# Attention's step in four ticks, one for each PSUM bank of four heads

## The edit

The step gets four ticks, one per bank g. In tick g the exponentials of bank g are made, and turned, split and attended behind each other from tick to tick, so that these run over from one step into the next (bank 3 is turned, and banks 2 and 3 are attended, in step t + 1). The scores are made for two banks at a time: banks 2 and 3 of block t in the second tick of step t, banks 0 and 1 of block t + 1 in its fourth. Transposes of the inputs and the q and k projections come a step earlier than before, the second norm's transpose, the logits and the routing a step later, the rank and the scatter too; the value projection stays a step ahead. The probabilities have one buffer in place of two. The banks of PSUM are dealt anew, with one bank for the transposed inputs and for q and k. The steps go to NB + 3 in place of NB + 2. GpSimd's and the queue's orders follow. No arithmetic is added or taken away.

ScalarE's order in a step is now: exponentials of bank 0, high parts of the turned bank 3 of the block before, of the transposed output and of the weight chunk; exponentials 1, high parts of turned bank 0, of the second norm, of q and k; exponentials 2, turned bank 1, values, the router's exponential; exponentials 3, turned bank 2, transposed inputs. VectorE's is: low parts of turned bank 2 (block before), maxima 1, low parts of the transposed output and of the weight chunk; turned bank 3 (block before), the second norm's low part, maxima 2, low parts of q and k; the normalized output of the block before, turned bank 0, maxima 3, logits, values, the residual and its statistics; turned bank 1, transposed inputs, maxima 0 of the next block, routing.

```diff
         mx = two("mx", [P, NH])
-        p = two("p", [P, NH, P])
-
-        bias32, bias_l = (p[i][0:2, 0:4 * D // P, :].rearrange("r h k -> r (h k)") for i in range(2))
...
-        t0, t1, m0, m1 = (ps[:, i, :] for i in range(4, 8))
-        t0v = t0.rearrange("p (n k) -> p n k", n=4)
-        qk_ps = m0.rearrange("p (n k) -> p n k", n=4)
-        av_ps = m0[:, 0:NH * VW].rearrange("p (h w) -> p h w", h=NH)
-        v_ps, o_ps = m1[:, 0:D], m1[:, 0:D]
-        ot_ps = m1[:, D:2 * D].rearrange("p (n k) -> p n k", n=KB)
-        xnt_ps = t1[:, 0:D].rearrange("p (n k) -> p n k", n=KB)
-        logit_ps = t1[:, D:D + E]
-        rank_ps = t1[:, D + E:D + 2 * E]
+        av_ps = ps[:, 4, 0:NH * VW].rearrange("p (h w) -> p h w", h=NH)
+        rank_ps = logit_ps = ps[:, 5, 0:E]
+        xnt_ps = ps[:, 5, 0:D].rearrange("p (n k) -> p n k", n=KB)
+        ot_ps = ps[:, 6, 0:D].rearrange("p (n k) -> p n k", n=KB)
+        v_ps, o_ps = ps[:, 6, 0:D], ps[:, 5, 0:D]
+        turn_ps = qk_ps = ps[:, 7, :].rearrange("p (n k) -> p n k", n=4)
...
-        FIRST, LO, HI, LAST = -2, 6, 30, NB + 2
+        FIRST, LO, HI, LAST = -2, 6, 28, NB + 3
...
-                if g == 0:
-                    wait(act, pt_mm, GRP * (b - 1))
+                wait(act, pt_mm, GRP * (b - 1) + g + 1)
                 for i in range(4):
                     n = 4 * g + i
-                    ins = act.activation(p[par][:, n, :], ps[:, g, i * P:(i + 1) * P], ACT.Exp, bias=mx[par][:, n:n + 1])
+                    ins = act.activation(p[:, n, :], ps[:, g, i * P:(i + 1) * P], ACT.Exp, bias=mx[par][:, n:n + 1])
...
+                if g == 0:
+                    wait(pe, on_ready, b)
+                    pe.wait_ge(v_ready, b + 1)
...
+            def score(b, pair, par):
+                if pair[0] == 0:
+                    pe.wait_ge(qk_ready, b + 1)
+                wait(pe, pt_ready, GRP * (b - 1) + pair[1] + 1)
+                for d in range(KB):
+                    for i, j in ((0, 0), (0, 1), (1, 0)):
+                        for g in pair:
+                            r = slice(32 * g, 32 * g + 32)
+                            ins = pe.matmul(ps[:, g, D * d:D * d + D], q[par][i][r, d, :],
+                                            km[par][j][r, d, :, :].rearrange("p i k -> p (i k)"),
+                                            start=(i == j), stop=(i == 1))
+                            if d == KB - 1 and i == 1:
+                                ins.then_inc(s_mm, 1)
...
             def step(t, par):
-                b = t
+                o = 1 - par
+                b = t - 4
+                if live(b, NB):
+                    pe.wait_ge(route_ready, b + 1)
+                    wait(pe, x2_ready, t - 2 if live(t - 3, NB) else NB)
+                    pe.matmul(rank_ps, before[:], mask[par][:], start=True, stop=False)
+                    pe.matmul(rank_ps, ones[:], msum[par][:], start=False, stop=True).then_inc(rank_mm, 1)
+                if live(t - 1, NB):
+                    turn(t - 1, 3)
+                    attend(t - 1, 2, o)
+                if isinstance(t, int) and t == FIRST + 1:
+                    pe.wait_ge(attn_w_ready, 1)
+                b = t + 1
                 if live(b, NB):
                     pe.wait_ge(acts_ready, b + 1)
...
+                b = t - 3
+                if live(b, NB):
+                    pe.wait_ge(xn2_ready, b + 1)
+                    if live(t - 4, NB):
+                        pe.wait_ge(pos_self, 3 * (t - 4) + 1)
+                    for k in range(KB):
+                        ins = pe.transpose(xnt_ps[:, k, :], xn2[o][:, k * P:(k + 1) * P], ident[:])
+                    ins.then_inc(xnt_mm, 1)
+
+                if live(t, NB):
+                    turn(t, 0)
+                if live(t - 1, NB):
+                    attend(t - 1, 3, o)
+                if live(t, NB):
+                    score(t, (2, 3), par)
+                b = t + 1
+                if live(b, NB):
+                    wait(pe, ot_ready, t - 1)
+                    for k in range(KB):
+                        three(pe, v_ps, parts(acts[o], KB + k), parts(wa, WV, k), k == 0, False)
+                    pe.matmul(v_ps, ones[:], bias[:, WV, :], start=False, stop=True).then_inc(v_mm, 1)
+                b = t - 3
+                if live(b, NB):
+                    pe.wait_ge(xnt_ready, b + 1)
+                    for k in range(KB):
+                        ins = three(pe, logit_ps, [xnt[o][:, i, k, :] for i in range(2)], parts(wg_hl, k),
+                                    k == 0, k == KB - 1)
+                    ins.then_inc(lr_mm, 1)
+
+                if live(t, NB):
+                    turn(t, 1)
+                    attend(t, 0, par)
+                b = t + 2
+                if live(b, NB):
+                    pe.wait_ge(xn_ready, b + 1)
+                    pe.wait_ge(in_loaded[par], 32 * half(b, par) + 32)
+                    wait(pe, qk_ready, b)
+                    for k in range(KB):
+                        pe.transpose(turn_ps[:, k, :], xn[par][:, k * P:(k + 1) * P], ident[:])
+                    for k in range(KB):
+                        ins = pe.transpose(turn_ps[:, KB + k, :], cs[par][:, k * P:(k + 1) * P], ident[:])
+                    ins.then_inc(acts_mm, 1)
+                b = t - 2
+                if live(b, NB):
+                    pe.wait_ge(ot_ready, b + 1)
+                    wait(pe, lr_ready, b)
+                    for k in range(KB):
+                        three(pe, o_ps, parts(ot, k), parts(wa, WO, k), k == 0, False)
+                    pe.matmul(o_ps, ones[:], bias[:, WO, :], start=False, stop=True).then_inc(oproj_mm, 1)
+
+                if live(t, NB):
+                    turn(t, 2)
+                    attend(t, 1, par)
+                if live(t + 1, NB):
+                    score(t + 1, (0, 1), o)
                 b = t - 1
-                    for g in range(GRP):
-                        turn(b, g, 1 - par)
-                b = t - 2
-                if live(b, NB):
-                        wait(pe, x2_ready, b)
+                    wait(pe, v_ready, b + 3 if live(b + 2, NB) else NB)
...
-                for pair in (range(GRP),):
-                    b = t - 1
-                    if live(b, NB):
-                        if live(t, NB):
-                            pe.wait_ge(qk_ready, t + 1)
-                        for g in pair:
-                            attend(b, g, 1 - par)
-                    b = t
-                    if live(b, NB):
-                        pe.wait_ge(qk_ready, b + 1)
-
-                        wait(pe, pt_ready, GRP * (b - 1) + pair[-1] + 1)
-                        for d in range(KB):
-                            for i, j in ((0, 0), (0, 1), (1, 0)):
-                                for g in pair:
-                                    r = slice(32 * g, 32 * g + 32)
-                                    ins = pe.matmul(ps[:, g, D * d:D * d + D], q[par][i][r, d, :],
-                                                    km[par][j][r, d, :, :].rearrange("p i k -> p (i k)"),
-                                                    start=(i == j), stop=(i == 1))
-                                    if d == KB - 1 and i == 1:
-                                        ins.then_inc(s_mm, 1)
...
-                b = t - 2
-                if live(b, NB):
-                    pe.wait_ge(xn2_ready, b + 1)
-                    for k in range(KB):
-                        ins = pe.transpose(xnt_ps[:, k, :], xn2[par][:, k * P:(k + 1) * P], ident[:])
-                    ins.then_inc(xnt_mm, 1)
```

More of the change, by code:

```diff
@@ L184, in attention @@
         mx = two("mx", [P, NH])
-        p = two("p", [P, NH, P])
-        bias32, bias_l = (p[i][0:2, 0:4 * D // P, :].rearrange("r h k -> r (h k)") for i in range(2))
+        p = buf("p", [P, NH, P])
+        bias32, bias_l = (p[0:2, i * 4 * D // P:(i + 1) * 4 * D // P, :].rearrange("r h k -> r (h k)") for i in range(2))
         bias_h = v["w1_hl"][0][0:2, 0:8 * D].bitcast(F16)
@@ L265, in step @@
                 if live(b, NB):
-                    wait(sp, xn_ready, b - 1)
+                    sp.wait_ge(attn_w_ready, 1)
+                    wait(sp, w_split[par], half(b, par))
+                    sp.dma_start(chunk_sb(stage[par][:], par), chunk_dram(b, par)).then_inc(w_staged[par], 16)
+                b = t - 3
+                if live(b, NB):
+                    wait(sp, xnt_ready, b + 1)
+                    sp.dma_start(v["xnt_dram"][bass.ds(b * P, P), :],
+                                 xnt[1 - par][:].rearrange("p i n k -> p (i n k)")).then_inc(xnt_stored[1 - par], 16)
+                b = t + 4
+                if live(b, NB):
                     wait(sp, acts_mm, b - 1)
@@ L269, in step @@
                     sp.dma_start(cs[par][:], v["ctx_rows"][bass.ds(b * P, P), :]).then_inc(in_loaded[par], 16)
-                if isinstance(t, int) and t < LO:
+                if isinstance(t, int) and FIRST <= t < LO:
```

(181 more changed lines are left out.)

186 lines of the change are left out of this document (53 added, 133 removed).

## The program it belongs to

```python
def _layernorm(x, axis=-1, eps=1e-05):
    m = jnp.mean(x, axis=axis, keepdims=True)
    v = jnp.var(x, axis=axis, keepdims=True)
    return (x - m) / jnp.sqrt(v + eps)
...
        q = proj(query, w_q, b_q)
        k = proj(key, w_k, b_k)
        v = proj(value, w_v, b_v)
        scores = jnp.einsum('bhqd,bhkd->bhqk', q, k) / jnp.sqrt(jnp.float32(D_K))
        attn = jax.nn.softmax(scores, axis=-1)
        out = jnp.einsum('bhqk,bhkd->bhqd', attn, v)
        out = out.transpose(0, 2, 1, 3).reshape(B, -1, HEAD_NUM * D_K)
        return out @ w_o.T + b_o
...
            logits = x @ Wg
            probs = jax.nn.softmax(logits, axis=-1)
            vals, idx = jax.lax.top_k(probs, TOP_K)
            weights = vals / (jnp.sum(vals, axis=-1, keepdims=True) + EPS)
            cw = jnp.zeros((T, E), dtype=x.dtype).at[jnp.arange(T)[:, None], idx].set(weights)
            hpre = jnp.einsum('th,ehf->tef', x, W1) + b1
            act = jax.nn.silu(hpre)
            y = jnp.einsum('tef,efh->teh', act, W2) + b2
            out = jnp.einsum('te,teh->th', cw, y)
            shared = jax.nn.silu(x @ Ws1 + bs1) @ Ws2 + bs2
            out = out + SHARED_SCALE * shared
...
    x = x + jnp.tanh(g_xattn[0]) * _L0_xattn_ref(_layernorm(x, axis=-1), ctx_1024, ctx_1024, L0_xattn_w_q, L0_xattn_b_q, L0_xattn_w_k, L0_xattn_b_k, L0_xattn_w_v, L0_xattn_b_v, L0_xattn_w_o, L0_xattn_b_o)
    x = x + jnp.tanh(g_ffn[0]) * _L0_ffn_ref(_layernorm(x, axis=-1), L0_ffn_Wg, L0_ffn_W1, L0_ffn_b1, L0_ffn_W2, L0_ffn_b2, L0_ffn_Ws1, L0_ffn_bs1, L0_ffn_Ws2, L0_ffn_bs2)
```

## Baseline

| what | value |
|---|---|
| median of 3 runs | 1175.79 us (1175.7 to 1177.37) |
| the profiled execution's own time | 1177.05 us |
| its span | 1175.2 us |
| PE busy | 950.1 us (81%) |
| DVE busy | 667.1 us (57%) |
| ACT busy | 637.3 us (54%) |
| POOL busy | 317.4 us (27%) |
| mean granted clock | 0.894 |

### One profiled run, no edit

One profiled execution on the slowest core, in us unless ns is written; L12 is line 12 of the kernel. 1 busy time (PEld: TensorE's weight loads), 2 busy tenths in 40 slices (PEclk: granted clock), 3 DMA queues, 4 the chain that ended last, 5 costly groups with the idle time before them and its releaser, 6 DMA issues.

```text
span 1175.2 us, 31229 instructions
## 1 busy us (share of the span) xinstructions
PE 950.1 (81%) x10109; PEld 834.2 (71%) x10110; DVE 667.1 (57%) x1475; ACT 637.3 (54%) x1505; POOL 317.4 (27%) x440
## 2 busy tenths in 40 slices
PE   3676667777776666640999999999999998999997
PEld 2566666666565555520898998999899897888886
DVE  4788888888888888843333323323323332455455
ACT  2766666666666666620655555554554553544542
POOL 5234444444444444330000000000000002445443
PEclk9778787777788888855999999999999999999999
DMA  4333222233223222115211111111111112333333
GB/s 137 106 111 98 95 92 84 97 98 98 94 93 98 86 95 96 46 54 184 65 56 45 45 54 46 43 54 53 36 54 54 43 37 89 103 106 124 118 107 100
DMA packets 84089, 96.71 MB, mean 82 GB/s; under 512 B 9416, under 2 KB 77648, under 8 KB 84048
## 3 DMA queue, kind: packets, MB, share of 16 engines
q1 hardware_dynamic: 73296, 75.01, 20.1%
q0 software_dynamic: 6144, 16.79, 4.4%
q10 hardware_dynamic: 4608, 4.37, 1.2%
HBM read 60.74 MB, written 35.39 MB: 82 GB/s over the span
## 4 chain that ended last, share of the span: by engine, by line
PE 43%; DMA 4%; DVE 3%; issue 1%; SPq 1%; ACT 1%; ACTq 1%; POOL 0%; DVEq 0%; POOLq 0%
PE ps L82 14%; PE ps L84 14%; PE ps L83 14%; DMA xg<-xnt_dram 2%; PE ps L1119 1%; DMA out<-og 1%; DMA b_sb<-in_b 1%; DVE og L1083 1%; SPq L882 0%; DVE cg L1080 0%; DVE cg L1075 0%; ACTq L924 0%; SPq L867 0%; ACT a L966 0%; ACT a_h L972 0%
## 5 line engine op out<-in xcount | busy, mean ns | idle before, releaser
L943 ACT ACTIVATE a<-ps,b_sb 128x256 f32<-128x256 f32 x312 | 130.5, 472 | 159.1 <-PE ps L84 156.6
L402 ACT ACTIVATE p<-ps,mx 128x128 f32<-128x128 f32 x512 | 142.9, 390 | 120.0 <-DVE mx L483 120.0
L82 PE MATMUL ps<-xbt_h,w_h 128*128 128x256 f16 x624 | 171.0, 274 | 3.4 <-DVE xbt_l L1035 3.4
L83 PE MATMUL ps<-xbt_l,w_h 128*128 128x256 f16 x624 | 170.9, 274 | 0.0
L84 PE MATMUL ps<-xbt_h,w_l 128*128 128x256 f16 x624 | 170.8, 274 | 0.0
L82 PE MATMUL ps<-w_h,a_h 128*128 x624 | 170.1, 273 | 0.1
L83 PE MATMUL ps<-w_l,a_h 128*128 x624 | 170.1, 273 | 0.0
L84 PE MATMUL ps<-w_h,a_l 128*128 x624 | 170.1, 273 | 0.0
L908 POOL COPY ig<-pos_all 128x1 uint32 (+1 forms) x64 | 8.7, 178 | 515.3 <-DMA ydisp<-og 451.5
L1035 DVE TENSOR_TENSOR xbt_l<-ps,xbt_h 128x512 f16<-128x512 f32 x39 | 27.0, 692 | 207.9 <-ACT xbt_h L948 207.9
L1039 DVE TENSOR_TENSOR a_l<-a,a_h 128x2048 f16<-128x2048 f32 x39 | 89.4, 2293 | 83.8 <-ACT a_h L952 83.8
(11 more groups left out here) (193 smaller groups left out, 2894.4 us busy)
## 6 DMA issues: line engine op xcount, KB each, us to landing
stage<-in_w SPq DMA_DIRECT2D x32, 512.0 KB, 3.5
xb<-xdisp SPq DMA_DIRECT2D x39, 256.0 KB, 2.6
ydisp<-og SPq DMA_DIRECT2D x39, 256.0 KB, 2.2
xs<-in_x SPq DMA_DIRECT2D x32, 128.0 KB, 2.1
cs<-in_ctx SPq DMA_DIRECT2D x32, 128.0 KB, 2.1
xr<-in_x SPq DMA_DIRECT2D x32, 128.0 KB, 2.1
x_dram<-x SPq DMA_DIRECT2D x32, 128.0 KB, 3.4
xnt_dram<-xnt SPq DMA_DIRECT2D x32, 128.0 KB, 1.7
```

Source lines behind the costliest of these rows:

```text
L82: eng.matmul(out, stationary[0], moving[0], start=start, stop=False)
L83: eng.matmul(out, stationary[0], moving[1], start=False, stop=False)
L402: ins = act.activation(p[par][:, n, :], ps[:, g, i * P:(i + 1) * P], ACT.Exp, bias=mx[par][:, n:n + 1])
L943: ins = act.activation(a32[:, f * R:(f + 1) * R], h_ps(f), ACT.Silu, scale=1 / WSCALE, bias=b1_sb[:, bass.ds(own_e * FB + f, 1)])
```

## A guess before measuring

VectorE was taken to bound the first stage at 13.0 us a step; with 1.2 us of waits left, some 32 steps save 38 us, less 8 us for draining, so 30 us: 1146 us predicted, range 1124 to 1176 us.

## Timing with the edit

Change in run time: +4.7%.

The changed kernel takes 1232.27 us (median of 4 runs, 1229.91 to 1233.05), the kernel before 1175.85 us in the same comparison: the ratio is 1.0473, with a 95% interval of 1.0455 to 1.0492. It is 56 us slower; 1146 us was forecast.

What follows compares the result with a forecast made beforehand.

Steps and rivals of the forecast that it cites:

- VectorE is the bound: First stage, 128-row blocks: VectorE's instructions stay the same, so its 13.0 us of a 15.4 us step remains the floor.
- A tick or a step of distance frees the chains: First stage's wait chains: each link gets a tick or step; VectorE's waits fall from 2.4 to 1.2 us a step.
- the forecast step of 14.2 us: First stage: 13.0 us of VectorE work plus 1.2 us of waits, 1.2 us less a step, 38 us over some 32.
- the old waits: VectorE's 2.4 us a step before: second norm's transpose split (1.0 us, the largest), exponentials, logits and small copies' latencies.
- TensorE's 3.7 us wait for the second norm: TensorE does nothing while GpSimd normalizes the same step's residual; the change feeds it the second norm a step later.
- halving the waits: VectorE, first stage: 1.2 us a step of waits left, half of those before, allowing for new waits around banks 2 and 3.
- TensorE pays 0.7 us a step for scores in pairs: Score matmuls: pairs of banks need 12 groups for 6, about 0.7 us a step more, inside TensorE's 4.4 idle us.
- Draining costs 8 us: End of the first stage: one more step and last chains with little overlap give 8 us back, so 30 us remain.
- The other side: Four ticks tie TensorE, ScalarE, VectorE in order; 0.7 us VectorE waiting each: 15.8 us a step, about 1196 us; slower: 0.17.

## Afterwards

### Why the prediction was wrong

The main cause of the 56 us is the order of VectorE's and TensorE's queues inside the ticks. It ties the engines into one chain a step long, so that a step costs the sum of the chain's pieces, 17.09 us in place of 15.40, and not the work of the busiest engine, 12.9 us. Moving three groups of instructions within their queues, with no work added or removed and the ticks left as they are, took the changed kernel from 1232.3 to 1168.8 us. (A tick is the quarter of a step that handles one PSUM bank; a bank is turned, that is transposed, by TensorE, split by ScalarE and VectorE, and attended, that is multiplied with the values, by TensorE.)

| kernel | time, us | a step, us |
|---|---|---|
| before | 1175.85 | 15.40 |
| changed | 1232.27 | 17.09 |
| changed, residual behind the split of bank 1 | 1195.83 | 15.99 |
| changed, end of the routing and ranks later | 1211.40 | 16.29 |
| changed, split of bank 0 ahead of q and k, output projection ahead of the input transposes | 1186.00 | 15.34 |
| changed, half of the score matmuls left out | 1218.17 | 16.52 |
| changed, the three moves together | 1168.76 | 14.88 |
| the three moves, half of the score matmuls left out | 1167.52 | 14.86 |

Point by point:

- *VectorE is the bound, 13.0 us a step, and stays the floor.* Its work did stay, 12.9 us a step. But a floor is not the time: with VectorE busy 151 of 200 us and TensorE 145 (200 to 400 us), neither bounds the changed step.
- *A tick or a step of distance frees the chains, and 1.2 us of VectorE's waits are left.* This is the step that failed. VectorE's waits measured 4.2 us a step, more than the 2.4 of before, and these 3.0 us over the forecast are what separates the forecast step of 14.2 us from 17.1. The distance was given to the old waits, and it worked there: TensorE's 3.7 us wait for the second norm is gone. But the hand-overs between the queues were now in other places, and three of them stood behind late products: the split of bank 1 behind the residual, which waits for the output projection; TensorE's turns and projections behind the ranks, which wait for the routing's end; the split of bank 0 behind the low parts of q and k. Each move of one alone gave 36, 21 and 46 us, together 63.5, not 104: the next link took over part of each (with the residual moved, TensorE's wait for the routing rose from 13.6 to 21.7 us in 200). Even with the three moves VectorE idles 2.4 us of a step of 14.88, as much as before the change, so halving the waits came true in no kernel that was run.
- *TensorE pays 0.7 us a step for scores in pairs, inside its idle time.* The size was right (two matmuls in place of four every 0.11 us), its place was not. Leaving that much out gave 14 us in the changed kernel and, with the three moves, 1.2 us, which the scatter of the runs doesn't tell from nothing. On a loop the idle time of an engine is no room: while it waits, the loop runs through another engine, and what is added to its own piece is added to the step (here 0.57 us of the step went with the 0.66 us that were left out).
- *Draining costs 8 us.* The stretch from the last maxima to the experts' first matmul grew by 3.2 us, and with the three moves by 0.9 (486.1 to 524.8 us, 38.7 in place of 37.8). With the three moves the step is 0.52 us shorter than before, 17 us in 32 steps, and the time fell by only 7.6, the span of the profiled execution by 9.1. Its stretch from the first to the last maxima (26.7 to 486.1 us) is 12.9 us shorter, so the first and last steps gain less than the middle ones; besides the 0.9, another 3.5 us go to the experts' stage, which takes 641.4 us to the end in place of 637.9.
- *The other side: each tick leaves 0.7 us of waiting, 15.8 us a step, 1196 us.* Its direction came true and half of its mechanism: the engines do tie each other up in order, but it is not each tick that costs. With three moves and all four ticks in place the time is below that of before. 20 us were given for it where 56 were measured, and slower had a chance of 0.17. Its 0.7 us was not worked out from anything: the orders of both queues stood in the diff, and following each engine's next wait through one step would have shown that the split of bank 1 can't start before the output projection ends.

TensorE's clock alone doesn't explain the loss: its granted share is 0.80 between 200 and 400 us in both kernels, and with the end of the routing moved alone it was 0.78 while the step became 0.8 us shorter. But the stretches at the lower level cost something where they fall on the chain. In the changed kernel TensorE went from the ranks through the q and k projections to the end of bank 0's turn in 5.8 us at a granted clock of 0.50 (from 304.3 us), and in 4.6 us at a mean of 0.66 (from 320.9 us). With the three moves the granted share rose to 0.84, so part of what they gave back may have come through the clock; how much was not separated.

The Trainium skill's page "Perfetto Trace Analysis", section "Identifying the Most-Contended Engine", advises to optimize the engine with the highest occupancy first. In the changed kernel that is VectorE, at 151 of 200 us, but what gave back the loss was the order, with no engine's work made less. With the three moves VectorE is at 168 of 200 us, and taking work off TensorE gives nothing that can be measured, which goes with the advice; no run took work off VectorE.

What stays open: how much of the gap between 14.88 us and VectorE's own 12.5 us of that kernel a better order could still close, why the same instructions count 13.0 us a step before and 12.5 there, and what share of the loss goes through the clock.

### What to carry to other kernels

Before finer stages are given to a software pipeline, follow the chain of waits once around a step through the in-order queues: for each instruction that another engine waits for, ask what stands ahead of it and when that can run. If the way round adds up to more than the busiest engine's work, the way round is the step. Where a waiting instruction isn't needed soon (a residual, the end of a routing), it goes behind those that release another engine: here that was worth 36 us for the residual alone, 21 us for the end of the routing, and 63.5 us together with the split of bank 0, which went ahead of low parts that were needed later.

### What the runs showed of the hardware

TensorE's clock can show as a step that changes length. The weight splits of the changed kernel at 307.54, 324.28, 341.85 and 358.58 us are 16.7, 17.6 and 16.7 us apart. The output projection's matmuls start every 0.11 us in one step (315.34 to 316.00 us, granted clock 1.00) and every 0.21 us in the next (332.10 to 333.38 us, granted clock 0.50). Two of them in the slower one, from TensorE's timeline of after:

```profile
332.10 0.42 PE L82 MATMUL ps<-wa_h,ot_h 128*128 128x256 f16 x1
332.31 0.42 PE L83 MATMUL ps<-wa_l,ot_h 128*128 128x256 f16 x1
```

That is the factor between 2.4 and 1.2 GHz, the two levels that the Trainium skill's page "TensorE: Matmul & The Clock Gate", section "What's actually happening", gives for the engine. Ahead of the slower stretch TensorE had sat idle 0.86 us for the split of bank 3 and 1.69 us for that of bank 0; ahead of the faster one it had sat idle 1.86 us for the split of bank 0, the longest of the three, and the clock stayed up. The seven matmuls take 1.7 us there in place of 0.9, on the loop. The input transposes just ahead of them start 0.88 us before them in place of 0.47, while the q and k projections of the same interval run in part at the higher level, so the 0.9 us of the longer step is a sum of several such terms.
